# Attention: wider bank ring and deeper lookahead for the score products of the last 20 key blocks

**Profiler page.** The page is one execution under the profiler, slowest core; times in us unless marked ns, Lnnn a source line. Parts: engine busy times, 40 slices in busy tenths (PEclk is TensorE's granted clock), DMA queues, the critical chain, the costliest instruction groups (busy, mean ns, idle before and its releaser), DMA issues.

```text
span 3430.5 us, 50295 instructions
## 1 busy us (share of the span) xinstructions
PE 3358.9 (98%) x19008; PEld 1475.1 (43%) x19008; DVE 2928.2 (85%) x3272; ACT 2489.4 (73%) x4825; POOL 560.8 (16%) x601
## 2 busy tenths in 40 slices
PE   7989889999999999999999999999999999999999
PEld 5655533333333333333333333333333333333377
DVE  7878778888888888888888888888888888888387
ACT  4655457777777777777777777777777777777643
POOL 3433311111111111111111111111111111111100
PEclk9999989999999999999999999999999999999899
DMA  5233321111111111111111111111111111110011
GB/s 199 105 113 111 109 82 52 41 40 41 41 41 40 41 41 42 41 42 41 41 42 41 41 41 41 41 42 41 41 42 41 42 42 41 41 41 5 1 50 49
DMA packets 196065, 177.62 MB, mean 52 GB/s; under 512 B 136560, under 2 KB 166512, under 8 KB 183280
## 3 DMA queue, kind: packets, MB, share of 16 engines
q1 hardware_dynamic: 194720, 173.56, 15.9%
q10 hardware_dynamic: 1104, 0.85, 0.1%
HBM read 121.84 MB, written 50.33 MB: 50 GB/s over the span
## 4 chain that ended last, share of the span: by engine, by line
PE 94%; DVE 2%; DMA 1%; issue 1%; ACT 1%; SPq 1%; POOL 0%; DVEq 0%; ACTq 0%
PE ps L1092 33%; PE ps L1109 30%; PE ps L946 15%; PE ps L923 7%; PE ps L999 3%; PE ps L974 3%; PE ps L1122 2%; PE ps L916 1%; DMA qk_scr<-rot 1%; PE ps L1116 1%; DMA k_slot<-qk_scr 1%; DVE rot L825 1%; DVE bn L721 0%; PE ps L1061 0%; ACT probs L688 0%
## 5 line engine op out<-in xcount | busy, mean ns | idle before, releaser
L783 DVE TENSOR_REDUCE mx<-ps 128x1 f32<-128x1024 f32 x2048 | 2411.6, 1218 | 321.0 <-PE ps L946 318.9
L688 ACT ACTIVATE probs<-ps 128x512 f32<-128x512 f32 x4096 | 2114.8, 603 | 481.5 <-PE ps L1092 476.0
L1092 PE MATMUL ps<-q_slot,k_slot 50*128 50x512 f32 x4096 | 1507.5, 449 | 7.6 <-ACT probs L688 7.2
L946 PE MATMUL ps<-k_slot,q_slot 48*128 48x512 f32 x4096 | 1234.8, 445 | 17.0 <-DVE mx L783 10.4
L1092 PEld LDWEIGHTS ps<-q_slot,k_slot 50*128 50x128 f32 x4096 | 682.0, 185 | 1231.0 <-ACT probs L688 1107.4
L1109 PE MATMUL ps<-probs,vsl 128*32 128x512 f32 x8192 | 1096.2, 607 | 0.7 <-ACT probs L688 0.7
L946 PEld LDWEIGHTS ps<-k_slot,q_slot 48*128 48x128 f32 x4096 | 514.7, 185 | 91.2 <-DVE mx L783 31.2
L489 POOL TENSOR_TENSOR rowsum<-oT,minus_one 128x16 f32<-128x16 f32 x64 | 186.4, 2913 | 811.7 <-DVE oT L872 811.7
L1109 PEld LDWEIGHTS ps<-probs,vsl 128*32 128x32 f32 x8192 | 161.4, 108 | 251.7 <-ACT probs L688 163.3
L506 POOL TENSOR_TENSOR xres<-y_sb,xres 128x256 f32<-128x256 f32 x64 | 47.6, 743 | 768.7 <-ACT y_sb L668 768.7
L567 ACT ACTIVATE relu<-ps 128x512 f32<-128x512 f32 x64 | 38.2, 597 | 153.2 <-PE ps L974 153.2
(11 more groups left out here) (60 smaller groups left out, 1554.6 us busy)
## 6 DMA issues: line engine op xcount, KB each, us to landing
q_slot<-qk_scr SPq DMA_DIRECT2D x128, 256.0 KB
k_slot<-qk_scr SPq DMA_DIRECT2D x128, 256.0 KB
qk_scr<-high SPq DMA_DIRECT2D x32, 512.0 KB, 4.7
qk_scr<-rot SPq DMA_DIRECT2D x32, 512.0 KB, 3.7
q_slot<-qk_scr SPq DMA_DIRECT2D x128, 128.0 KB
k_slot<-qk_scr SPq DMA_DIRECT2D x128, 128.0 KB
v_scr<-vout SPq DMA_DIRECT2D x16, 512.0 KB, 3.0
out<-xres SPq DMA_DIRECT2D x16, 512.0 KB, 2.9
```

Source lines behind the costliest of these rows:

```text
L688: nc.scalar.activation(probs[:, s % 2, j, :], bank(("score", n, s, j)), ACT.Exp, scale=SCALE).then_inc(exps, 1)
L783: nc.vector.tensor_reduce(mx[:, b % 2, pair // 2, pair % 2:pair % 2 + 1], m_ps[:, k:k + 2, :].rearrange("p a n -> p (a n)"), AX.X, ALU.max ...
L946: return nc.tensor.matmul(m_ps[:, kc % 2 if PAIRS * n + u // 2 < EARLY_PAIRS else kc, :], q_slot[n % BATCH][rows, qb * P:(qb + 1) * P].bit ...
L1092: nc.tensor.matmul(bank(("score", n, s, j)), k_slot[b][rows, s * P:(s + 1) * P].bitcast(F32R), q_slot[b][rows, j * 512:(j + 1) * 512].bitc ...
```

**Timings so far.**

| | us |
|---|---|
| median of three runs | 3431.28 (3425.07 to 3446.03) |
| profiled execution | 3432.63 |
| span of its trace | 3430.5 |
| PE busy over the span | 3358.9 (98%) |
| DVE busy | 2928.2 (85%) |
| ACT busy | 2489.4 (73%) |
| exponential of one unit (line 688), mean | 0.603 |

**Reference program.**

```python
x = x + 0.5 * ffn(layernorm(x))
x = x + attention(layernorm(x))      # 16 heads of 16 features, rotary q and k
x = x + 0.5 * ffn(layernorm(x))
# attention: softmax(q k^T / 4) v for each of 4 x 16 heads, then out @ proj_w.T + proj_b
# ffn: sigmoid(xr @ W_r.T) * (relu(xk @ W_k.T)**2 @ W_v.T), xr and xk mix each token with the one before
```

**Patch.** From key block 12 of head 62 on (`WIDE_FROM`), the ring has seven banks (0 to 6) in place of three, and from key block 10 of the last head on, when banks 0 and 1 go to the feed-forward stage, it has five (2 to 6). PE issues the scores of a key block after the values product of the block before, in one run, up to `lookahead` units past the end of that block: three before the stretch (as in the kernel before), six in the seven-bank part, and four in the five-bank part. In the kernel before, one unit of the current block and three of the next are issued there. The first turn in the wide ring waits for all maxima. Before the transposes of the feed-forward stage, PE now waits until the last turns in banks 0 and 1 have been read. The number of products, of exponentials and of values products is the same.

```diff
--- before.py
+++ after.py
@@ -94,20 +94,45 @@
     return None
 
 
+def lookahead(n, s):
+
+    if n == HEADCOUNT - 1 and s >= OPEN_STEP - 1:
+        return 4
+    return 6 if (n, s) >= WIDE_FROM else 3
+
+
 def ring_turns():
 
-    turns = []
+    turns, ends, issued = [("score", 0, 0, j) for j in range(3)], {}, 3
+    first = {}
     for n in range(HEADCOUNT):
         for s in range(KB):
-            turns += [("score", n, s, j) for j in range(QC - 1)]
+            first[n, s] = len(turns)
             if misc_turn(n, s):
                 turns.append((misc_turn(n, s), n, s, None))
-            turns.append(("score", n, s, QC - 1))
-    return turns
-
-
-TURNS = ring_turns()
+            end = min(UNITS * n + QC * (s + 1) + lookahead(n, s), UNITS * HEADCOUNT)
+            ends[n, s] = max(end, issued)
+            turns += [("score", u // UNITS, u % UNITS // QC, u % QC) for u in range(issued, end)]
+            issued = ends[n, s]
+    return turns, ends, first
+
+
+def ring_banks():
+
+    wide, narrow = FIRST[WIDE_FROM], FIRST[HEADCOUNT - 1, OPEN_STEP - 1]
+    banks = [4 + k % RING if k < wide else (k - wide) % 7 if k < narrow else 2 + (k - narrow) % 5 for k in range(len(TURNS))]
+    had, before = {}, []
+    for k, b in enumerate(banks):
+        before.append(had.get(b))
+        had[b] = k
+    opened = [max(k for k in range(narrow) if banks[k] == b) for b in (0, 1)]
+    return banks, before, opened
+
+
+WIDE_FROM = (HEADCOUNT - 2, 12)
+TURNS, ENDS, FIRST = ring_turns()
 TURN = {t: k for k, t in enumerate(TURNS)}
+BANKS, BEFORE, OPENED = ring_banks()
 
 
 def macaron(nc, x, wqkv_t, bqk, bv2, wp_t, pb, wr_t, wk_t, wv_t, mu, cos, sin, ident, out):
@@ -313,7 +338,7 @@
             return isinstance(n, int) and n == v
 
         def bank(turn):
-            return ring[:, TURN[turn] % RING, :]
+            return ps[:, BANKS[TURN[turn]], :]
 
 
         @block.sync
@@ -1067,9 +1092,14 @@
 
             def bank_free(turn):
 
-                k = TURN[turn] - RING
-                if k < 0:
-                    return
+                k = BEFORE[TURN[turn]]
+                if TURN[turn] == FIRST[WIDE_FROM]:
+                    pe.wait_ge(mxd, PAIRS * HEADCOUNT)
+                if k is not None:
+                    turn_done(k)
+
+            def turn_done(k):
+
                 kind, n, s, j = TURNS[k]
                 if kind == "score":
                     pe.wait_ge(exps, UNITS * n + QC * s + j + 1)
@@ -1092,6 +1122,16 @@
                 nc.tensor.matmul(bank(("score", n, s, j)), k_slot[b][rows, s * P:(s + 1) * P].bitcast(F32R),
                                  q_slot[b][rows, j * 512:(j + 1) * 512].bitcast(F32R), start=True, stop=True).then_inc(sps, 1)
 
+            wide_units = iter(range(ENDS[HEADCOUNT - 2, 11], UNITS * HEADCOUNT))
+            left = [ENDS[HEADCOUNT - 2, 11]]
+
+            def scores_to(end):
+
+                while left[0] < end:
+                    u = next(wide_units)
+                    left[0] = u + 1
+                    score_unit(u // UNITS, u % UNITS // QC, u % QC)
+
             def next_score(n, s, j):
 
                 n, s = (n, s + 1) if s + 1 < KB else (n + 1, 0)
@@ -1131,7 +1171,8 @@
             def head(n, b, h):
                 for s in range(KB):
                     if n == HEADCOUNT - 1 and s == OPEN_STEP - 1:
-                        pe.wait_ge(mxd, PAIRS * HEADCOUNT)
+                        for k in OPENED:
+                            turn_done(k)
                         transpose_chunk(t_ps, xn, f2.xn, f2.tps, 0)
                     if s:
                         add_values(n, s - 1)
@@ -1148,6 +1189,9 @@
                     elif misc == "shift":
                         transpose_shift(n + 1, to)
                     units = max_units(n, s)
+                    if (n, s) >= WIDE_FROM:
+                        scores_to(ENDS[n, s])
+                        continue
                     score_unit(n, s, QC - 1)
                     if units:
                         u, of = units[0][1], n + units[0][0]
```

**Effect.** Faster: a run takes 0.58% less time than it did.

| | before | after |
|---|---|---|
| median of 11 runs each, us | 3425.73 (3423.29 to 3446.03) | 3412.76 (3410.80 to 3420.89) |
| profiled execution, us | 3432.63 | 3410.80 |
| span of its trace, us | 3430.5 | 3408.4 |

The ratio on record is 0.9942, with a 95% interval from 0.9925 to 0.996. The median falls by 13.0 us and the mean of the 11 executions by 15.9 us, from 3429.7 to 3413.8; the ratio stands for 19.9 us. How it weights the executions is not shown; what follows uses the medians and the traces. Two of the 11 executions of the kernel before took some 20 us more than its median, and the kernel after has none like that; its longest took 3420.89 us.

What follows compares the result with a forecast made beforehand. The prediction took ACT to bound a block at 2.07 us; the stretch falls from 62.4 to 46.7 us, 15.7 less, and the feed-forward product saves about 1.3: together 17 on 3431.3, so 3414 us, range 3405 to 3424.

Steps and rivals of the forecast that it cites:

- The bound: Last attention blocks before the change: a repeating chain of waits sets 2.6 us a key block, with no engine full.
- The block after the change: Same blocks with six units ahead: exponentials follow each other, and ACT bounds a block at 2.07 us.
- The mis-sized term: ACT's exponentials in the stretch after the change: 80 at 0.517 us make 41.4 us.
- The other terms: Rest of the stretch: ACT's copies and projection wait 3 us, two waits 1, last values product and start 1.3.
- PE's share: PE's work per block after the change: 0.99 + 4 x 0.24 = 1.95 us, so it just keeps up.
- The clock: Granted clock 0.50 from about 3224 us before; after, expected to stay at 1.00 or fall too late to matter.
- the product after the stretch: First feed-forward product, 4.76 us before: starting at full clock would save about 1.3 us.
- The sum: Whole kernel: stretch 15.7 us shorter plus about 1.3 in the feed-forward stage, together 17 us on 3431.3.
- The other side: Clock falls right at the stretch's start: PE binds at 3.4 us a block, 68 us against 62.4, about 3437 in all.

**Why the prediction was right, and what in it was off.**

The main cause of the gain is that ACT no longer runs dry. In the last 20 key blocks of attention, ACT did its four exponentials of a block in 2.07 us and then idled 0.55 us, because PE's fourth score waited for a bank and the next ones came after the values product. With up to six score units issued ahead in seven banks ACT has scores in store. With the clock at 1.00 in both, the stretch of these blocks went from 55.73 to 43.73 us, 12.0 us, which is nearly the whole fall of the median, from 3425.73 to 3412.76 us.

- **The bound.** The prediction said that a chain through PE and ACT sets the block at 2.6 us, and that no engine is full. Shown: with seven and five banks, three units ahead and only the fourth score's wait put back, the block was 2.61 us again, against 2.18 without that wait.
- **Which part of the change does it.** A ring of four banks with three units ahead, one bank more than before, took 47.80 us for the stretch: 7.9 us of the 12.0. There the block is 2.18 us, 1.06 values product, 0.48 score, 0.59 exponential and 0.04, since the last score of a block still comes after the values product. The lookahead takes this last exponential out of the chain: 1.96 us and 43.73 us, the other 4.1 us. Seven and five banks without the lookahead were worse than four (50.73 us). PE then waits for banks 0 and 1 before the feed-forward transposes, the clock fell for a moment behind this wait, and ACT has too little in store: it idled 3.76 us there, in the changed kernel 0.33 us.
- **The block after the change.** Forecast was 2.07 us, bound by ACT, with PE at 1.95. Measured are 1.96 us, with ACT and PE even. The mis-sized term is the exponential: 80 at 0.517 us were 41.4, taken from runs of four, each of which carries about 0.1 us of start (2.07 - 4 x 0.493). In a run of 32 they take 0.493. Three of the 80 were also done beside the first values product; the other 77, in runs of 32, 8, 17 and 20, took 38.1 us. The other terms together were 5.3 us by forecast, and what is left of the stretch is 5.6. PE's share was forecast well in sum, though its parts moved: the values product took 1.06 us for 0.99 and four scores 0.90 for 0.96. The stretch was 43.7 us where 46.7 were forecast.
- **The clock.** The prediction held that after the change it stays at 1.00; it did in the trace, with PE busy 8.7 to 10 us of 10 by window. But it also counted about 8 us as gained from the clock (blocks of 4.06 us before, and 1.3 us of the product after the stretch), and took the one trace of before for the kernel. Two further traces of the unchanged kernel had 1.00 throughout, with stretches of 55.73 us and times of 3424.12 and 3427.24 us. This is the step that failed: how far the clock falls differs from one execution to the next, and the median one, at 3425.7 us, is close to the two traced without a fall. With two products a block added in PE's idle time, which left the block at 2.61 us, the median was 3425.98 us against 3429.04 for the kernel before beside it, the mean 3426.1 against 3432.7, and the spread of the times 5 us against 27. So an estimate from these two means is that the falls cost 6.6 us on the mean of many executions, though the interval for the ratio of the two kernels, 0.9981 to 1.0004, takes in 1; a quick execution loses nothing to them. The product after the stretch took 3.63 us after the change where the first trace had 4.76: 1.1 us, for the 1.3 of the forecast.
- **The sum.** Forecast were 17 us less on 3431.3, a median of three runs. On the 11-run median it was 13.0 less on 3425.7. Without its clock part the forecast would have been 55.7 - 46.7 = 9 us; the exponentials were rated 3.3 us too slow and the rest 0.3 us too quick, which gives the 12.0 us measured. The 8 us for the clock were too much for most executions. These misses and the higher start of 3431.3 us partly cancel, so it is in part luck that the median of 3412.76 us lies 1.3 us from the 3414 of the forecast, whose range was 3405 to 3424.
- **The other side.** A fall of the clock right at the start, named as the way to no gain, did not come in the trace of the kernel after. With only the fourth score's wait put back it came after some 15 us, and blocks at clock 0.50 made the stretch 75.27 us long.

**What to carry to other kernels.**

Write out one period of the steady state as a chain, and ask of each link whether a buffer or only an order of issue puts it there: here one bank took out one wait and earlier issue the next, and each was worth about 0.2 to 0.4 us a block. Take the cost of one operation from the length of run that the change will make, not from short runs that each carry a start. Before a gain is put down to the clock, look at the spread of the times of before, and at the mean clock of each execution: one trace shows one execution.

**What the runs showed of the hardware.**

The granted clock of the same program differed between executions. With the same 2.61 us schedule, PE busy about 8.2 to 9.2 us of 10, it stayed at 1.00 through the stretch in two traces and fell once after some 43 us in a third. With the fourth score's wait put back in the changed kernel, which gives the same schedule, it fell after some 15 us, rose and fell again. Over 25 executions of the unchanged kernel the time follows the mean clock: 0.994 in the nine up to 3425.45 us, 0.987 to 0.985 in the seven from 3442.86 us on. So the long executions are those in which the clock was lower for longer; no trace of one was taken, and that it fell in the last 20 key blocks, as in the traces, is likely and not shown.

With PE raised to between 9.1 and 9.6 us of 10 by two products a block that nobody reads, ten executions stayed within 5 us of each other, and the one traced had 1.00. But PE's busy share alone does not sort the kernels: with seven and five banks and three units ahead, PE was busy only 7.5 to 8.2 us of 10, and ten executions stayed within 6.3 us of each other, at mean clocks of 0.992 to 0.994. Why the clock falls in one execution and not in the next stays open.
